# A mixture-of-experts layer: routed tiles of 128 slots, results added into the output by indirect DMAs, shared tiles first

## The edit

Routed tiles have 128 slots, so there are 44 of them. A slot's row in `xslot_d` is two floats longer and carries the token's number and its weight; the scatters of the second choice wait for those of the first. All ten shared tiles (the last has 128 tokens) come first and are stored straight to the output. ScalarE weights each routed result when it takes it out of PSUM, and GpSimd adds its 128 rows into the output by an indirect DMA with an add, each waiting for the one before. Empty slots add into 128 spare rows behind the output, which the host cuts off. The four last weight pieces move from step 5 to steps 7 and 8. The mixing stage, `yslot_d` and `shared_d` are gone.

```diff
-SLOT_TILES = (TOP * ROWS + ROUTED * (FFN_TILE - 1)) // FFN_TILE
+ROUTED_TILE = 128
+SLOT_TILES = (TOP * ROWS + ROUTED * (ROUTED_TILE - 1)) // ROUTED_TILE
+SLOT_HALVES = ROUTED_TILE // P
+SLOT_COLS = DIM + 2
...
-PHASES = (("shared", SHARED_EARLY, FFN_TILE), ("routed", SLOT_TILES, FFN_TILE),
-          ("shared", SHARED_LATE, FFN_TILE), ("shared", 1, ROWS % FFN_TILE))
+PHASES = (("shared", SHARED_TILES), ("routed", SLOT_TILES))
...
-LATE_AT = {2: (16, 17), 3: (18, 19), 5: (20, 21, 22, 23)}
+LATE_AT = {2: (16, 17), 3: (18, 19), 7: (20, 21), 8: (22, 23)}
...
+        def load_slots(t):
+            if t.step is None or t.step >= 1:
+                sp.wait_ge(y_out, t.n - 1)
+            if t.step is None or t.step >= 2:
+                sp.wait_ge(ids_ready, t.k - 1)
+            sp.dma_start(xg[:, t.slot, 0:SLOT_HALVES],
+                         xslot_d[bass.ds(t.k * ROUTED_TILE, ROUTED_TILE), :].rearrange("(s p) d -> p s d", p=P)
+                         ).then_inc(xg_loaded[1][t.slot], 16)
...
+        for choice in range(TOP):
+            if choice:
+                pool.wait_ge(scattered, 16 * TILES * choice)
...
+        def add_results(t):
+
+            pool.wait_ge(y_out, t.n + 1)
+            pool.wait_ge(ids_ready, t.k + 1)
...
+                pool.wait_ge(added, 16 * SLOT_HALVES * t.k)
+            for half in range(SLOT_HALVES):
+                pool.indirect_dma_start(out[:], bass.IndirectOffsetOnAxis(ap=ids[:, t.slot, half:half + 1], axis=0),
+                                        yo[:, t.slot, half], None, compute_op=ALU.add).then_inc(added, 16)
+
+        def slot_ids(t):
...
+            pool.wait_ge(xg_loaded[1][t.slot], 16 * (t.k_turn + 1))
+            if t.step is None or t.step >= 2:
+                pool.wait_ge(added, 16 * SLOT_HALVES * (t.k - 1))
+            nc.gpsimd.tensor_copy(ids[:, t.slot, 0:SLOT_HALVES], xg[:, t.slot, 0:SLOT_HALVES, SLOT_ID]
+                                  ).then_inc(ids_ready, 1)
...
-            nc.scalar.activation(yo[:, t.slot], banks[:, 5:7, 0:DIM], ACT.Copy, scale=1 / (W_SCALE * H_SCALE)
-                                 ).then_inc(y_out, 1)
+            if t.step == 0 or t.step == 1:
+                act.wait_ge(y_stored[t.slot], 16 * SHARED_TILES // 2)
+            else:
+                act.wait_ge(added, 16 * SLOT_HALVES * (t.k - 1))
+            for half in range(SLOT_HALVES):
+                last = nc.scalar.activation(yo[:, t.slot, half], banks[:, 5 + half, 0:DIM], ACT.Identity,
+                                            scale=xg[:, t.slot, half, SLOT_WEIGHT:SLOT_WEIGHT + 1])
+            last.then_inc(y_out, 1)
...
-        dve.wait_ge(weight_ready, 1)
-        for t in range(TILES):
-            combine(t)
```

More of the change, by code:

```diff
@@ L92, in __init__, with width_of @@
         self.first = peeled and at == 0
+def width_of(phase, t):
+    if PHASES[phase][0] == "routed":
+        return ROUTED_TILE
+    return FFN_TILE if t.k < SHARED_TILES - 1 else LAST_SHARED
+FIRST_ROUTED = Tile((0, 0), STARTS[1], STARTS[1], False, True)
 def pipeline(engine, count, stages, start=0, straight=False):
@@ L271, in program @@
     o_stored = [sem(f"o_stored{s}") for s in range(2)]
-    row_zero, slots_zero = sem("row_zero"), sem("slots_zero")
+    pads_loaded, slots_zero, spare_zero = (sem(n) for n in ("pads_loaded", "slots_zero", "spare_zero"))
     route_loaded, h0t_loaded = sem("route_loaded"), [sem(f"h0t_loaded{s}") for s in range(2)]
@@ L283, in program @@
         sem(n) for n in ("routed_step", "gap_ready", "growth_ready", "hot_ready", "rank_made", "weight_ready", "pos_ready"))
-    scattered = sem("scattered")
+    scattered, token_ids_placed, weight_placed = (sem(n) for n in ("scattered", "token_ids_placed", "weight_placed"))
     xg_loaded = [[sem(f"xg_loaded{p}_{s}") for s in range(2)] for p in range(len(PHASES))]
@@ L292, in program @@
     y_stored = [sem(f"y_stored{s}") for s in range(2)]
[L293 to L296, removed]
+    ids_ready, added = sem("ids_ready"), sem("added")
     def stored_counts(sems, count, each=16):
@@ L414, in keep_normalised @@
             sp.wait_ge(xn_ready, t.n + 1)
-            sp.dma_start(xn_all[:, bass.ds(t.n, 1)].rearrange("p o d -> p (o d)"), xn4[:, t.slot]).then_inc(xn_kept[t.slot], 16)
+            sp.dma_start(xn_all[:, bass.ds(t.n, 1), 0:DIM].rearrange("p o d -> p (o d)"), xn4[:, t.slot]).then_inc(xn_kept[t.slot], 16)
         sp.wait_ge(o_made, 4 * CHUNKS)
-        for dst, src in ((wr32, a["router"]), (rb_row, a["router_bias"].partition_broadcast(P)),
-                         (rev, a["rev"].partition_broadcast(P)), (slt, a["slt"]), (ones, a["ones"])):
-            sp.dma_start(dst[:], src).then_inc(route_loaded, 16)
+        for dst, src in ((wr32[:], a["router"]), (rb_row[:], a["router_bias"].partition_broadcast(P)),
+                         (rev[:], a["rev"].partition_broadcast(P)), (slt[:], a["slt"]), (ones[:], a["ones"]),
+                         (token_ids[:], a["token_ids"])):
+            sp.dma_start(dst, src).then_inc(route_loaded, 16)
         pipeline(sp, TILES, [(0, load_residual), (1, store_h1), (2, keep_normalised)])
@@ L423, in _ @@
             sp.wait_ge(stored, count)
[L426 to L450, removed]
+        def load_residual_pair(t):
+            if t.n >= 2:
+                sp.wait_ge(y_out, t.n - 1)
+            halves = width_of(0, t) // P
+            sp.dma_start(xg[:, t.slot, 0:halves, 0:DIM],
+                         h1_d[bass.ds(t.k * FFN_TILE, halves * P), :].rearrange("(s p) d -> p s d", p=P)
+                         ).then_inc(xg_loaded[0][t.slot], 16)
@@ L452, in load_late_pieces, with load_first_slots, load_later_slots @@
+        def load_first_slots(t):
+            if t.step == SHARED_TILES - 1:
+                sp.wait_ge(scattered, 16 * TOP * TILES)
+                load_slots(FIRST_ROUTED)
+        def load_later_slots(t):
+            if t.step != 0:
+                load_slots(t)
         def load_late_pieces(t):
@@ L457, in load_late_pieces @@
                 sp.dma_start(w_stage[:, late % 2], a["pieces"][n]).then_inc(late_loaded[late % 2], 16)
[L459 to L468, removed]
-        for t in range(TILES):
[L470 to L478, removed]
+        pipeline(sp, SHARED_TILES, [(0, load_residual_pair), (0, load_late_pieces), (2, store_shared), (1, load_first_slots)],
+                 STARTS[0], True)
+        pipeline(sp, SLOT_TILES, [(0, load_later_slots)], STARTS[1], True)
+        for stored, count in stored_counts(y_stored, SHARED_TILES):
             sp.wait_ge(stored, count)
@@ L508, in shares @@
                                         ).then_inc(prob_ready, 1)
[L511 to L513 removed]
+        pool.dma_start(zero_row[:], a["pad_rows"]).then_inc(pads_loaded, 16)
+        pool.wait_ge(pads_loaded, 16)
+        pool.dma_start(out[ROWS:ROWS + ROUTED_TILE, :].rearrange("(s p) d -> p s d", p=P),
+                       zero_row[:, :, 0:DIM]).then_inc(spare_zero, 16)
+        for half in range(SLOT_HALVES):
+            pool.dma_start(xslot_d.rearrange("(n s p) d -> s p n d", p=P, s=SLOT_HALVES)[half],
+                           zero_row[:, half].unsqueeze(1).to_broadcast([P, SLOT_TILES, SLOT_COLS])
+                           ).then_inc(slots_zero, 16)
         pipeline(pool, CHUNKS, [(1, shares)])
         pool.wait_ge(x4_ready, TILES)
[L517 removed]
+        pool.wait_ge(slots_zero, 16 * SLOT_HALVES)
         nc.gpsimd.memset(prod[:], 0.0).then_inc(prod_zero, 1)
@@ L521, in _ @@
             pool.wait_ge(kept, count)
+        pool.wait_ge(route_loaded, 16 * 6)
+        nc.gpsimd.tensor_copy(xn_all[:, :, SLOT_ID], token_ids[:]).then_inc(token_ids_placed, 1)
+        pool.wait_ge(token_ids_placed, 1)
         pool.wait_ge(pos_ready, 1)
-        for t in range(TILES):
-            for choice in range(TOP):
+        pool.wait_ge(weight_ready, 1)
+        for choice in range(TOP):
+            if choice:
+                pool.wait_ge(scattered, 16 * TILES * choice)
+            nc.gpsimd.tensor_scalar(xn_all[:, :, SLOT_WEIGHT], weight[:, choice], 1 / (W_SCALE * H_SCALE), 1.0,
+                                    ALU.mult, ALU.mult).then_inc(weight_placed, 1)
+            pool.wait_ge(weight_placed, choice + 1)
+            for t in range(TILES):
@@ new lines, in slot_ids @@
+        def slot_ids(t):
+            if t.step == 0:
+                pool.wait_ge(late_ready, PIECES - LATE_FIRST)
+            pool.wait_ge(xg_loaded[1][t.slot], 16 * (t.k_turn + 1))
[3 more added lines that the diff above has]
+                                  ).then_inc(ids_ready, 1)
+        pipeline(pool, SLOT_TILES, [(2, add_results), (0, slot_ids)], STARTS[1], True)
@@ L709, in routed_results @@
             act.wait_ge(down_made, t.n + 1)
-            act.wait_ge(y_stored[t.slot], 16 * t.turn)
-            nc.scalar.activation(yo[:, t.slot], banks[:, 5:7, 0:DIM], ACT.Copy, scale=1 / (W_SCALE * H_SCALE)
-                                 ).then_inc(y_out, 1)
```

(97 more changed lines are left out.)

110 lines of the change are left out of this document (59 added, 51 removed).

## The program it belongs to

```python
x = layernorm(h)                                  # 2432 x 256
out = silu(x @ sg.T) * (x @ su.T) @ sd            # shared expert, inner width 704
scores, idx = top_k(softmax(x @ wr.T + rb), 2)
w = scores normalised, spread over the 7 experts
for e in range(7):
    out = out + w[:, e] * _expert(x, rg[e], ru[e], rd[e])
h = h + out
```

## Where the time went without the edit

| what | value |
|---|---|
| time, median of 3 (lowest, highest) | 985.36 us (985.12, 985.5) |
| span of the profiled execution | 983.5 us |
| TensorE busy, share of the span | 713.5 us, 73% |
| VectorE, ScalarE, GpSimd busy | 464.7, 369.5, 120.8 us |
| `xg<-xslot_d`, 25 loads of 256 KB, issue to landing | 2.8 us (median) |
| `h_d<-h`, 19 transfers of 128 KB, issue to landing | 1.7 us (median) |
| `picked<-yslot_d` indirect DMA, GpSimd | 38, mean 972 ns each |
| `xslot_d` scatter, GpSimd | 38, mean 1107 ns each |

### One profiled run, no edit

The page is one execution under the profiler, slowest core; times in us unless marked ns, Lnnn a source line. Parts: engine busy times, 40 slices in busy tenths (PEclk is TensorE's granted clock), DMA queues, the critical chain, the costliest instruction groups (busy, mean ns, idle before and its releaser), DMA issues.

```text
span 983.5 us, 18999 instructions
## 1 busy us (share of the span) xinstructions
PE 713.5 (73%) x6420; PEld 576.4 (59%) x6420; DVE 464.7 (47%) x1009; ACT 369.5 (38%) x654; POOL 120.8 (12%) x123
## 2 busy tenths in 40 slices
PE   3656664788888872348685599999999999999400
PEld 2444442567776662226564478888888888878300
DVE  4688772265555552565443334444434444434333
ACT  3465652345445442333233233333333333333100
POOL 2010111000000000000771000000000000010165
PEclk9899996778888876557798789999999999999855
DMA  5223226533333222551555101111111111111265
GB/s 157 69 95 102 90 70 220 159 90 91 91 91 90 90 87 65 174 167 38 176 189 182 43 23 44 44 43 43 43 43 43 43 43 43 43 55 44 70 183 154
DMA packets 76223, 89.17 MB, mean 91 GB/s; under 512 B 26372, under 2 KB 66220, under 8 KB 76052
## 3 DMA queue, kind: packets, MB, share of 16 engines
q1 hardware_dynamic: 70916, 72.05, 23.4%
q0 software_dynamic: 5264, 16.52, 5.1%
HBM read 53.02 MB, written 33.03 MB: 87 GB/s over the span
## 4 chain that ended last, share of the span: by engine, by line
PE 35%; DVE 18%; DMA 17%; issue 9%; ACT 8%; POOL 6%; SPq 3%; DVEq 2%; ACTq 1%; POOLq 0%
PE banks L1254 17%; PE banks L1273 7%; DMA xg<-xslot_d 6%; POOL xslot_d L525 4%; DMA attn_d<-ob 4%; PE banks L1086 3%; DMA picked<-yslot_d,pos 3%; PE banks L1158 2%; PE banks L1126 2%; SPq L376 2%; PE banks L1220 2%; ACT silu L693 2%; DVE prod L986 2%; ACT expert_w L641 1%; DVE q L837 1%
## 5 line engine op out<-in xcount | busy, mean ns | idle before, releaser
L1254 PE MATMUL banks<-xh,expert_w 128*128 128x256 f16 x1650 | 195.3, 275 | 1.5 <-DVE xh L972 1.5
L1273 PE MATMUL banks<-expert_w,hT 128*128 (+3 forms) x1242 | 160.0, 276 | 38.0 <-DVE hT L1001 37.2
L1254 PEld LDWEIGHTS banks<-xh,expert_w 128*128 x1650 | 160.8, 99 | 26.2 <-issue 7.0
L1273 PEld LDWEIGHTS banks<-expert_w,hT 128*128 128x128 f16 (+1 forms) x1242 | 118.1, 98 | 63.7 <-DVE hT L1001 38.8
L693 ACT ACTIVATE silu<-banks 128x512 f32<-128x512 f32 (+1 forms) x105 | 61.9, 590 | 173.9 <-PE banks L1254 173.8
L986 DVE SCALAR_TENSOR_TENSOR prod<-banks,silu 128x512 f32<-128x512 f32 (+1 forms) x70 | 47.8, 683 | 130.2 <-ACT silu L693 130.0
L1001 DVE TENSOR_TENSOR hT<-prod,hT 128x512 f16<-128x512 f32 (+1 forms) x105 | 71.9, 685 | 73.2 <-ACT hT L703 73.2
L1126 PE MATMUL banks<-xnT,mqk 128*128 128x304 f16 (+1 forms) x384 | 74.3, 360 | 36.6 <-DVE q L837 27.4
L703 ACT ACTIVATE hT<-prod 128x512 f16<-128x512 f32 (+1 forms) x105 | 65.5, 624 | 93.2 <-DVE prod L986 57.4
L535 POOL DMA_INDIRECT picked<-yslot_d,pos x38 | 36.9, 972 | 417.3 <-DMA yslot_d<-yo 358.6
L1086 PE MATMUL banks<-wtok,zT 128*128 128x256 f16 x342 | 45.5, 293 | 52.0 <-DVE zT L765 52.0
(11 more groups left out here) (141 smaller groups left out, 766.2 us busy)
## 6 DMA issues: line engine op xcount, KB each, us to landing
w_stage<-in_pieces SPq DMA_DIRECT2D x24, 768.0 KB, 5.7
pix<-in_patches SPq DMA_DIRECT2D x19, 384.0 KB, 3.0
xslot_d<-zero_row POOLq DMA_DIRECT2D x1, 6400.0 KB, 24.9
xg<-xslot_d SPq DMA_DIRECT2D x25, 256.0 KB, 2.8
yslot_d<-yo SPq DMA_DIRECT2D x25, 256.0 KB, 2.9
h_d<-h SPq DMA_DIRECT2D x19, 128.0 KB, 1.7
v_d<-v SPq DMA_DIRECT2D x19, 128.0 KB, 1.7
vbd<-v_d SPq DMA_DIRECT2D x64, 38.0 KB
```

The lines of the kernel that those rows point to most:

```text
L1254: last = nc.tensor.matmul(banks[:, bank, FFN_TILE * block:FFN_TILE * block + width], pieces(d, wp, slice(cols + P * block, cols + P * bloc ...
L1273: last = nc.tensor.matmul(banks[:, 5 + half, 0:DIM], hT[0:rows, t.slot, hp, block, P * half:P * half + P], pieces(2, wp, slice(DIM * block ...
```

## Forecast, written ahead of the run

It took TensorE to bound the routed stage before, and the input load to set the narrow tile: 593 + 334 + 9 = 936 us of span, plus 2 us between span and time and some 4 us, 942 us; range 912 to 980.

## Measured

Change in run time: +4.2%.

| | before | after |
|---|---|---|
| time, median (lowest, highest), 4 runs each | 985.34 us (985.12, 985.5) | 1026.62 us (1026.11, 1028.28) |
| span of the profiled execution | 983.5 us | 1024.3 us |
| TensorE, VectorE, ScalarE, GpSimd busy | 713.5, 464.7, 369.5, 120.8 us | 779.4, 459.9, 391.0, 162.2 us |

The changed kernel is slower: ratio 1.0419, 95% interval 1.0404 to 1.0434. The forecast was 942 us.

What follows compares the result with a forecast made beforehand.

Steps and rivals of the forecast that it cites:

- What bounds the kernel, and what goes away: Routed stage before: bound by TensorE, 297 of 307 us busy; mixing (about 57 us) and 55 us of late shared tiles removed.
- The start of the routed stage: First routed gate at about 593 us instead of 567, with shared tiles ahead partly filling the 16.4 us stall.
- the time of a routed tile: Routed tile of 128 slots: TensorE work about 6.0 us, the tile about 7.6 us, 44 tiles 334 us.
- the change of stage: Allowance of some 4 us in the forecast sum for the change of stage.
- The input load ends the wait: Routed tile: next input loaded (about 2.2 us) only after the result leaves PSUM; about 4 us from gate and up 0.
- The adds are hidden: Routed tiles: adds of about 1.3 us GpSimd and 3 to 5 us landing fit under a tile; only the last is exposed.
- The drain of about 9 us: End of the kernel: the last add is exposed, with about 9 us of drain.
- The strongest way to the slower side: Routed tiles: gaps drop the clock, half the matmuls at 1.2 GHz, 3 us more a tile, about 1,070 us; slower overall 0.10.

## Afterwards

### Why the prediction was wrong

The main cause: on narrow tiles TensorE is held up by the register instructions in its own stream, which pick the expert's weights. With the weights of one fixed expert at static addresses (the choice of the expert left out) and nothing else changed, the routed tile fell from 9.47 to 7.41 us and the kernel from 1026.6 to 938.7 us.

- **What bounds the kernel, and what goes away.** The prediction took the routed stage of the kernel before for bound by TensorE, and the last 3.5 shared tiles and the mixing as removed from the end. Right: from the last routed transposes to the end it was 124.4 us before and 23.9 us after. With only the tile width put back to 256 the kernel took 931.6 us, so all of the change but the narrow tile is worth about 54 us.
- **The start of the routed stage.** The first routed gate was forecast at 593 us and measured at 598.2 us. The 16.4 us stall of TensorE, behind VectorE at the late weight pieces, became two of 4.7 and 3.6 us, as the split over two steps promised. 2.6 us ahead of the first gate are "issue", and they belong to the choice of the expert: with one comparison for the expert's number in place of six, and one number to load ahead of it in place of six, this gap was gone.
- **The step that failed: the time of a routed tile.** TensorE's own work was put at 6.0 us a tile, from matmuls of 57 ns, and the tile at 7.6 us by its input load. The tile measured 9.47 us, and 9.02 us with the input loaded a tile earlier, so TensorE's own stream takes 9.0 us and not 6.0. 44 times the difference of 9.47 and 7.6 is 82 us, of 84.6 us between forecast and result; the later start gives 5 more, and the 4 us put down for the change of stage did not come. (The prediction's own terms, 6.0 us and a load that comes 4 us instead of 2.7 after gate and up 0, add up to 7.3, not 7.6.)

  The 57 ns came from the last shared tile, the only one of the kernel before with 128 columns. The pace was right for it, but its weights lie at addresses fixed when the program is built. A routed tile picks its expert by register, with register instructions among its matmuls. If the last matmul's 0.22 us is taken off a group and the rest divided by the matmuls ahead of it, the three groups of the routed tile go at (2.14 - 0.22) / 23 = 83 ns, (1.75 - 0.22) / 23 = 67 ns and (1.45 - 0.22) / 17 = 72 ns; with static addresses at (1.50 - 0.22) / 23 = 56 ns and the like. That is 0.64 + 0.24 + 0.28 = 1.16 us a tile.

  The rest of the 2.06 us that static addresses gave a tile is gaps: 0.4 to 0.9 us ahead of the gate and up group and up to 0.65 us ahead of the down group, before each of which the expert's number is worked out, and smaller ones ahead of the others, less what the wait for the input grew by (from 0.17 us a tile in the mean to 0.97). With one comparison in place of six, a tile took 8.90 us, so most of the cost is between the matmuls. The kernel before had the same instructions and could not show their price: its matmuls take 109 ns, and on tiles of 256 slots static addresses gave only 0.15 us of 12.31, all of it in the first step (9.2 instead of 13.9 us). What is shown is the price of register instructions and register addresses together; that it lies with the instructions is argued from the distances inside a group, 63, 61 and 124 ns from start to start, the long one always with a register instruction in it (as is the one of 61 ns), against 56 ns with static addresses.
- **The input load ends the wait.** Half right. The model of it (load only after the result, about 4 us from the end of a tile's first gate and up group to the next tile's transposes) gave 7.6 us a tile, and with static addresses, where it holds, the tile took 7.41 us and TensorE waited 0.8 to 1.1 us for the load in a step. In the kernel as it was changed the register instructions filled most of that wait (0.17 us a tile were left); loading the input a tile earlier gave only 0.45 us a tile, 1009.4 us in all.
- **The adds are hidden.** Right: they take 1.57 us of GpSimd (forecast as 1.3) and 3.8 us to land (3 to 5), and they were still hidden in a tile of 6.28 us, with static addresses and the early input together, when the kernel took 886.1 us. The drain of about 9 us was right too: the last add was issued at 1014.96 us, the end was at 1024.3.
- **The strongest way to the slower side** was named as a dropped clock. The granted clock was 1.00 from 700 to 1000 us; the short gaps of every tile did not bring it down. It was 0.50 at the stage's start, from 598 to 604 us, behind the gap of 2.6 us. The side came true by another way, which the prediction had not named.

The Trainium skill, in "Perfetto Trace Analysis" (section "Sequencer Loop"), says that an engine's sequencer reads one instruction after the other, pushes an engine instruction into a queue and executes a control instruction itself. The runs agree with it: the gate and up 1 group starts with 14 matmuls at 57 ns, as if they had been queued ahead, and goes on at 79 ns, and the wide tile, whose matmuls last 109 ns, lost nothing from its second step on. The Trainium skill's "TensorE: Matmul & The Clock Gate" (section "Wait — 56ns, not 53.3ns?") gives about 55.6 ns from start to start for matmuls of 128 columns at full clock. The trace with static addresses agrees, at 56 ns; with addresses in registers this case shows 67 to 83.

What stays open: what a single register instruction costs (there are two for every three matmuls), how much of it the matmul with a register address takes by itself, and why the two kernels with 256-slot tiles reached the shared tiles some 8 us later (up to 4 us of it is spread between runs of the 128-slot kernels).

### What to carry to other kernels

Before a tile is made narrower, look at what else stands in the engine's instruction stream: a matmul whose operand's address hangs on a register brings register instructions with it, which were free here at 109 ns a matmul and set the pace at 56. The price of a matmul is to be read from a row with the same kind of addresses, not only the same shape; if none is there, half the width is not half the time. And where one limit lies close behind another (here 7.4 us by the input load behind 9.0 us by the instruction stream), each edit alone shows less than both together: 2.06 and 0.45 us a tile alone, 3.19 together. An experiment that is to keep a register address needs a value that the compiler cannot work out: a comparison that was always true by its declared bounds became a constant and took the register instructions with it.

### What the runs showed of the hardware

- TensorE's register instructions between matmuls do not appear as busy time or as rows in the profile. They show as a longer time per matmul at full clock (67 to 83 ns instead of 56 in the mean of a group; 57 for the first 14 matmuls of a group and 79 for the other ten) and as gaps called "issue" or put down to an instruction that was not waited for.
- An indirect DMA that adds 128 rows of 1 KB into DRAM costs GpSimd 1.57 us and lands after 3.8 us (median), against a median of 0.95 us of GpSimd for a gather and 0.97 us for a scatter of as many rows. Neither one in each 6.28 us tile nor two in each 12.31 us tile held TensorE up.
- Gaps of 0.3 to 1.0 us in every tile left the granted clock at 1.00; behind the stalls of 3.6 to 6.6 us in the shared tiles 12 matmuls took 2.63 to 2.85 us instead of 1.47, and the granted clock was 0.50 from 485 to 489 us. Behind the gap of 2.6 us ahead of the first routed gate it was 0.50 as well, from 598 to 604 us.
